# Graph attention on one core: normalisations moved to ScalarE, negated scores with one VectorE instruction per head, another order of the work

## The edit

LayerNorm's application, `(x - mean) * rstd`, moves from VectorE to ScalarE, as `x * rstd + (-mean * rstd)`; GpSimd works out the shift `-mean * rstd` with two more operations of 128x4 elements, for each of the two normalisations. The scale of the query weights changes its sign, so that the scores come out negative; the edge bias changes its sign too, and the place of the maximum is taken by a minimum. In place of one addition over all eight heads (128x1024) and one reduction over them, VectorE runs one `tensor_tensor_reduce` for each head (128x128), which adds the bias, writes the sum and keeps its minimum. ScalarE's exponential then takes `scale=-1.0`, and waits for the eight instructions instead of for the reduction. The order of the operations changes on TensorE, ScalarE, VectorE and the DMA queue, and with it the banks. GpSimd's order is kept.

```diff
--- before.py
+++ after.py
@@ -38,16 +38,17 @@
 TOK = GB * P
 SCALE = 1.0 / float(np.sqrt(HD))
 EPS = 1e-5
-MASKED = -1e30
+MASKED = 1e30
+ABOVE = 3e38
 LAND = RPB * 16
 
 
-UNITS = [("v", 0, 0, 0), ("nt", 0, -2, 1), ("nt", 1, -2, 2), ("proj", 0, -1, 3), ("v", 1, 0, 0),
-         ("mix", 1, -1, 3), ("up", 0, -2, 1), ("up", 1, -2, 2), ("up", 2, -2, 0), ("up", 3, -2, 1),
-         ("proj", 1, -1, 3), ("up", 4, -2, 2), ("up", 5, -2, 0), ("mix", 2, -1, 3), ("up", 6, -2, 1),
-         ("up", 7, -2, 2), ("proj", 2, -1, 3), ("down", 0, -2, 0), ("xt", 0, 1, 1), ("xt", 1, 1, 2),
-         ("mix", 3, -1, 3), ("down", 1, -2, 0), ("proj", 3, -1, 3), ("down", 2, -2, 1), ("down", 3, -2, 2),
-         ("qk", 0, 1, 0), ("qk", 1, 1, 1), ("qk", 2, 1, 2), ("mix", 0, 0, 3), ("qk", 3, 1, 0)]
+UNITS = [("mix", 0, -1, 3), ("nt", 0, -2, 0), ("nt", 1, -2, 1), ("qk", 2, 0, 2), ("qk", 3, 0, 0),
+         ("up", 0, -2, 1), ("proj", 0, -1, 3), ("up", 1, -2, 2), ("v", 1, 0, 0), ("up", 2, -2, 1),
+         ("mix", 1, -1, 3), ("up", 3, -2, 2), ("up", 4, -2, 0), ("proj", 1, -1, 3), ("up", 5, -2, 1),
+         ("up", 6, -2, 2), ("mix", 2, -1, 3), ("up", 7, -2, 0), ("proj", 2, -1, 3), ("xt", 0, 1, 1),
+         ("xt", 1, 1, 2), ("down", 0, -2, 0), ("mix", 3, -1, 3), ("down", 1, -2, 1), ("down", 2, -2, 2),
+         ("proj", 3, -1, 3), ("qk", 0, 1, 0), ("down", 3, -2, 1), ("v", 0, 1, 2), ("qk", 1, 1, 0)]
 PLACE = {(kind, i): at for at, (kind, i, _, _) in enumerate(UNITS)}
 PER_GROUP = {"down": GB, "v": 2, "qk": 4, "up": FC, "xt": DC, "nt": DC, "mix": GB, "proj": GB}
 FIRST, EARLY, LATE = -2, 4, 2
...
@@ -325,6 +333,7 @@
             sp.dma_start(w2_raw, w2.rearrange(chunked, p=P)).then_inc(w2_loaded, 16)
 
             def body(step):
+                fetch_blocks(step, -1, 1)
                 send_blocks(step, -1, 2)
                 load_adj(step, 2)
                 fetch_blocks(step, -1, 2)
@@ -332,13 +341,12 @@
                 fetch_blocks(step, -1, 3)
                 store(step, -2, 0)
                 send_blocks(step, 0, 0)
+                store(step, -2, 1)
                 fetch_blocks(step, 0, 0)
-                store(step, -2, 1)
+                store(step, -2, 2)
                 send_blocks(step, 0, 1)
-                store(step, -2, 2)
+                store(step, -2, 3)
                 load_x(step, 2)
-                store(step, -2, 3)
-                fetch_blocks(step, 0, 1)
 
             steps(sp, groups, body)
 
@@ -535,40 +543,40 @@
                 mm.then_inc(full["down"], 1)
 
             def body(step):
-                values(step, 0, 0)
+                mix(step, -1, 0)
                 flip(step, -2, "nt", 0)
                 flip(step, -2, "nt", 1)
+                query_key(step, 0, 2)
+                query_key(step, 0, 3)
+                up(step, -2, 0)
+                project_out(step, -1, 0)
+                up(step, -2, 1)
+                values(step, 0, 1)
                 score(step, 0, 0)
-                project_out(step, -1, 0)
-                values(step, 0, 1)
+                up(step, -2, 2)
                 mix(step, -1, 1)
-                up(step, -2, 0)
-                up(step, -2, 1)
-                up(step, -2, 2)
                 up(step, -2, 3)
+                up(step, -2, 4)
                 project_out(step, -1, 1)
-                up(step, -2, 4)
                 up(step, -2, 5)
+                up(step, -2, 6)
                 mix(step, -1, 2)
-                up(step, -2, 6)
+                score(step, 0, 1)
                 up(step, -2, 7)
-                score(step, 0, 1)
                 project_out(step, -1, 2)
-                down(step, -2, 0)
                 flip(step, 1, "xt", 0)
                 flip(step, 1, "xt", 1)
+                down(step, -2, 0)
+                score(step, 0, 2)
                 mix(step, -1, 3)
-                score(step, 0, 2)
                 down(step, -2, 1)
+                down(step, -2, 2)
                 project_out(step, -1, 3)
-                down(step, -2, 2)
+                query_key(step, 1, 0)
+                score(step, 0, 3)
                 down(step, -2, 3)
-                score(step, 0, 3)
-                query_key(step, 1, 0)
+                values(step, 1, 0)
                 query_key(step, 1, 1)
-                query_key(step, 1, 2)
-                mix(step, 0, 0)
-                query_key(step, 1, 3)
 
             steps(pe, groups, body)
 
@@ -598,10 +606,10 @@
                 if not step.has(off):
                     return
 
-                act.wait_ge(max_ready, step.through(off, GB, b))
+                act.wait_ge(scores_taken, step.through(off, GB, b))
                 for h in range(half * 4, half * 4 + 4):
                     a = act.activation(soft[:, b % 2, h, :], soft[:, b % 2, h, :], ACT.Exp,
-                                       bias=nmax[:, b % 2, h:h + 1], accum_out=rsum[:, b % 2, h:h + 1])
+                                       bias=nmin[:, b % 2, h:h + 1], scale=-1.0, accum_out=rsum[:, b % 2, h:h + 1])
                 a.then_inc(prob_ready[half], 1)
 
             def attn_hi(step, off, b):
@@ -650,6 +658,26 @@
                     act.wait_ge(wa_loaded[3], 16)
                     act.activation(wa_hi[:, 3, :, :], wa_raw[:, 3, :, :], ACT.Copy).then_inc(hi_made, 1)
 
+            def norm1(step, off, b):
+                if not step.has(off):
+                    return
+                if b == 0:
+                    act.wait_ge(x_rstd, step.through(off, 1, 0))
+                    need(act, full["xt"], step.through(off - 1, DC, DC - 1))
+                act.activation(xhat[:, b, :], xin[:, step.parity_of(off), b, :], ACT.Identity,
+                               scale=rstd1[:, b:b + 1], bias=shift1[:, b:b + 1]).then_inc(xhat_ready, 1)
+
+            def norm2(step, off, b):
+                if not step.has(off):
+                    return
+                if b == 0:
+                    act.wait_ge(n_rstd, step.through(off, 1, 0))
+                    need(act, full["nt"], step.through(off - 1, DC, DC - 1))
+                    if step.at_first(off):
+                        act.wait_ge(lo_made, 7)
+                act.activation(nhat[:, b, :], x1[:, step.parity_of(off), b, :], ACT.Identity,
+                               scale=rstd2[:, b:b + 1], bias=shift2[:, b:b + 1]).then_inc(nhat_ready, 1)
+
             def gelu(step, off, m):
                 if not step.has(off):
                     return
@@ -671,44 +699,52 @@
                 act.activation(hid_hi[:, m, :], hid[:, m % 3, :], ACT.Copy).then_inc(hid_hi_ready, 1)
 
             def body(step):
-                query_key_copy(step, 0, 3)
-                exponential(step, -1, 3, 0)
-                values_copy(step, 0, 0)
+                query_key_copy(step, 0, 1)
+                attn_hi(step, -1, 0)
                 flip_hi(step, -2, "nt", 0)
                 flip_hi(step, -2, "nt", 1)
                 exponential(step, -1, 3, 1)
-                attn_hi(step, -1, 1)
-                values_copy(step, 0, 1)
+                query_key_copy(step, 0, 2)
+                exponential(step, -1, 3, 0)
+                query_key_copy(step, 0, 3)
                 gelu(step, -2, 0)
                 hidden_hi(step, -2, 0)
                 gelu(step, -2, 1)
                 hidden_hi(step, -2, 1)
+                values_copy(step, 0, 1)
                 gelu(step, -2, 2)
+                attn_hi(step, -1, 1)
+                norm1(step, 1, 0)
+                norm1(step, 1, 1)
                 gelu(step, -2, 3)
+                norm1(step, 1, 2)
+                gelu(step, -2, 4)
                 hidden_hi(step, -2, 2)
-                gelu(step, -2, 4)
+                norm1(step, 1, 3)
                 hidden_hi(step, -2, 3)
                 hidden_hi(step, -2, 4)
                 gelu(step, -2, 5)
+                gelu(step, -2, 6)
                 attn_hi(step, -1, 2)
                 hidden_hi(step, -2, 5)
-                gelu(step, -2, 6)
                 hidden_hi(step, -2, 6)
                 gelu(step, -2, 7)
                 hidden_hi(step, -2, 7)
+                flip_hi(step, 1, "xt", 0)
                 exponential(step, 0, 0, 1)
+                flip_hi(step, 1, "xt", 1)
                 exponential(step, 0, 0, 0)
-                flip_hi(step, 1, "xt", 0)
-                flip_hi(step, 1, "xt", 1)
                 attn_hi(step, -1, 3)
                 exponential(step, 0, 1, 0)
                 exponential(step, 0, 1, 1)
+                query_key_copy(step, 1, 0)
                 exponential(step, 0, 2, 1)
                 exponential(step, 0, 2, 0)
-                query_key_copy(step, 1, 0)
-                query_key_copy(step, 1, 1)
-                query_key_copy(step, 1, 2)
-                attn_hi(step, 0, 0)
+                norm2(step, -1, 0)
+                norm2(step, -1, 1)
+                norm2(step, -1, 2)
+                norm2(step, -1, 3)
+                values_copy(step, 1, 0)
```

(132 more changed lines are left out.)

## What the kernel has to compute

```python
def _ln(x, g, b):
    mu = jnp.mean(x, axis=-1, keepdims=True)
    var = jnp.mean((x - mu) ** 2, axis=-1, keepdims=True)
    return (x - mu) * jax.lax.rsqrt(var + EPS) * g + b
# x (128, 128, 256) float32; adj (128, 128, 128) int32; H = 8 heads of HD = 32
nx = _ln(x, ln1_g, ln1_b)
q, k, v = (nx @ w + b for each of wq/bq, wk/bk, wv/bv), split into heads
bias = jnp.where(adj > 0, 0.1 * adj * adj, -jnp.inf)[:, None]
attn = jax.nn.softmax(einsum('bhqd,bhkd->bhqk', q, k) / sqrt(HD) + bias, axis=-1)
out = einsum('bhqk,bhkd->bhqd', attn, v), heads joined again
x1 = x + (out @ wo + bo)
n2 = _ln(x1, ln2_g, ln2_b)
return x1 + gelu(n2 @ w1 + b1) @ w2 + b2        # w1 256 x 1024, w2 1024 x 256
```

## Baseline

| | before |
|---|---|
| median of three runs | 1495.12 us |
| the profiled execution, its own time | 1498.11 us |
| its span in the trace | 1496.3 us |
| TensorE (PE) busy, matmuls | 1382.7 us (92%), 11580 of them |
| VectorE (DVE) busy | 1296.4 us (87%), 2258 instructions |
| ScalarE (ACT) busy | 1026.7 us (69%), 3080 instructions |
| GpSimd (POOL) busy | 529.1 us (35%) |
| ScalarE copy of 128x256 from PSUM (L613), mean of one | 379 ns |
| ScalarE copy of 128x512 from SBUF (L671), mean of one | 629 ns |
| granted TensorE clock, mean | 0.98 of full speed |
| chain that ended last: PE, DVE, ACT, issue, POOL | 54%, 16%, 12%, 12%, 5% |

### Profiler output for the unedited kernel

One profiled execution on the slowest core, in us unless ns is written; L12 is line 12 of the kernel. 1 busy time (PEld: TensorE's weight loads), 2 busy tenths in 40 slices (PEclk: granted clock), 3 DMA queues, 4 the chain that ended last, 5 costly groups with the idle time before them and its releaser, 6 DMA issues.

```text
span 1496.3 us, 33799 instructions
## 1 busy us (share of the span) xinstructions
PE 1382.7 (92%) x11580; PEld 1168.6 (78%) x11580; DVE 1296.4 (87%) x2258; ACT 1026.7 (69%) x3080; POOL 529.1 (35%) x424
## 2 busy tenths in 40 slices
PE   7689999999999999999999999999999999999988
PEld 6567788778788778788778788777778877878867
DVE  4888989899989899898999898999898999898863
ACT  3666777767777766778766677766677776677752
POOL 2344322444332444332344432344432244432210
PEclk9789999999999999999999999999999999999989
DMA  4443334443334343333344333344433444332330
GB/s 141 134 134 121 113 100 132 128 147 119 122 104 127 120 144 129 123 104 121 116 144 133 124 111 108 124 136 139 127 112 98 130 130 147 119 112 99 110 108 25
DMA packets 147255, 180.14 MB, mean 120 GB/s; under 512 B 13584, under 2 KB 130576, under 8 KB 147216
## 3 DMA queue, kind: packets, MB, share of 16 engines
q1 hardware_dynamic: 147216, 179.63, 37.7%
HBM read 95.69 MB, written 83.89 MB: 120 GB/s over the span
## 4 chain that ended last, share of the span: by engine, by line
PE 54%; DVE 16%; ACT 12%; issue 12%; POOL 5%; DVEq 0%; DMA 0%; ACTq 0%; POOLq 0%; SPq 0%
PE work L369 17%; PE work L370 14%; PE work L371 14%; ACT soft L603 6%; DVE wa_raw L816 5%; POOL rstd L1009 4%; PE work L445 4%; DVE soft L804 3%; ACT L603 3%; DVE soft L780 2%; PE work L471 2%; PE area L425 2%; ACT late_memory L661 2%; ACT qk_all L646 1%; DVE x L837 1%
## 5 line engine op out<-in xcount | busy, mean ns | idle before, releaser
L603 ACT ACTIVATE soft<-soft,nmax 128x128 f32<-128x128 f32 x1024 | 396.8, 393 | 102.8 <-DVE nmax L788 102.3
L1006 POOL TENSOR_TENSOR ve<-mv,eps 128x4 f32<-128x4 f32 x64 | 13.8, 216 | 890.8 <-DVE mv L853 812.7
L369 PE MATMUL work<-w_hi,hid_parts 128*128 128x256 f32 x1024 | 289.5, 283 | 0.6 <-DVE res L920 0.6
L371 PE MATMUL work<-w_hi,hid_parts 128*128 128x256 f32 x1024 | 286.6, 280 | 0.0
L370 PE MATMUL work<-w_lo,hid_parts 128*128 128x256 f32 x1024 | 285.8, 279 | 0.0
L646 ACT ACTIVATE qk_all<-work,bqk_col 128x512 f32<-128x512 f32 x128 | 87.7, 687 | 194.5 <-PE work L371 194.5
L909 DVE TENSOR_TENSOR hid_parts<-late_memory,hid_parts 128x512 fp32r<-128x512 f32 x256 | 172.3, 683 | 55.2 <-ACT hid_parts L671 55.2
L369 PE MATMUL work<-nt_hi,w_hi 128*128 128x512 f32 x512 | 209.0, 408 | 1.9 <-DVE nt_lo L899 1.9
L661 ACT ACTIVATE late_memory<-work,b_col 128x512 f32<-128x512 f32 x256 | 174.5, 683 | 52.4 <-PE work L371 50.2
L370 PE MATMUL work<-nt_lo,w_hi 128*128 128x512 f32 x512 | 202.3, 395 | 0.0
L371 PE MATMUL work<-nt_hi,w_lo 128*128 128x512 f32 x512 | 200.7, 392 | 0.0
(11 more groups left out here) (90 smaller groups left out, 3053.6 us busy)
## 6 DMA issues: line engine op xcount, KB each, us to landing
moved_blocks<-wa_raw SPq DMA_DIRECT2D x128, 512.0 KB, 2.6
probt<-moved_blocks SPq DMA_DIRECT2D x512, 128.0 KB, 2.8
xin<-in_x SPq DMA_DIRECT2D x32, 512.0 KB, 4.5
out<-res SPq DMA_DIRECT2D x128, 128.0 KB, 2.3
adj_in<-in_adj SPq DMA_DIRECT2D x32, 256.0 KB, 3.3
res<-in_L_gnn_w SPq DMA_DIRECT2D x1, 1024.0 KB, 10.5
late_memory<-in_L_gnn_w SPq DMA_DIRECT2D x1, 1024.0 KB, 12.2
wa_raw<-in_L_gnn_wq SPq DMA_DIRECT2D x1, 256.0 KB, 3.9
```

What stands on the lines that cost most here:

```text
L369: pe.matmul(o, lhs_hi, rhs_hi, start=first, stop=False)
L371: return pe.matmul(o, lhs_lo, rhs_hi, start=False, stop=last)
L603: a = act.activation(soft[:, b % 2, h, :], soft[:, b % 2, h, :], ACT.Exp, bias=nmax[:, b % 2, h:h + 1], accum_out=rsum[:, b % 2, h:h + 1])
```

## Measured

Run time went down by 4.7%.

The changed kernel takes 1424.5 us (median of four runs, 1422.74 to 1426.19) against 1494.89 us; the ratio is 0.9531, with a 95% interval of 0.9514 to 0.9547. The profiled execution took 1422.74 us and has a span of 1420.9 us. Busy times before and after: TensorE busy 1382.7 and 1358.1 us, VectorE 1296.4 and 1104.2, ScalarE 1026.7 and 1138.8, GpSimd 529.1 and 572.5.

What follows compares the result with a forecast made beforehand. The prediction took TensorE to bound the kernel, with only its idle time to win. Half of 32 x 2.4 = 77 us of waits was expected to go: 1495 - 39 = 1456 us, range 1428 to 1492 us.

Steps and rivals of the forecast that it cites:

- What bounds the kernel: TensorE, busy 188 to 190 of 200 us in steady stretches; its matmuls don't change, so only idle time can go.
- Of 32 x 2.4 = 77 us I expect half to be won: TensorE's waits for `res` (1.55 us) and the `qk_all` bank (0.85 us) a group; predicted gain 39 us.
- The new order of banks: On TensorE, other products separate `qk` and `result` from the products behind them; both waits, 2.4 us a group, should mostly go.
- VectorE's load: Falls 1.5 to 7.5 us a group: normalisations leave (4.7 and about 1.6), while per-head instructions cost 2.1 to 3.6 a graph.
- the longer chain of the second normalisation: Residual, statistics, GpSimd, then ScalarE; it has some 12 us of matmuls to hide behind.
- The way to a slower kernel: Per-head instructions keep VectorE nearly full; late banks, waiting transposes, 2.9 us idle a group, 1511 us; chance of slower 0.12.

## Looking back

### Why the prediction missed: the waits went nearly whole, and the rows of idle time undercount them

The kernel went from 1494.9 to 1424.5 us, 70 us faster; the forecast was 39 us faster, 1456 us, with a range of 1428 to 1492.

**The main cause.** TensorE hardly stands still any more for a PSUM bank (the memory that it writes its results to) that VectorE or ScalarE has yet to empty. Before, it waited 1.55 us a group for `res`, where VectorE adds the perceptron's output, and 0.85 us for ScalarE's copy of queries and keys, `qk_all`; after, 0 and 0.28 us. The new order and banks, which were not tried apart, are enough for this: with them alone, both normalisations on VectorE and two instructions over all heads, the kernel took 1426.2 us, 69 us less. The new arithmetic isn't needed for the measured gain, though by itself, in the old order, it brings 56 us (1439.0 us) by another way: VectorE hands `res` back in time, and only the wait for `qk_all` stays. The two remedies don't add up, since both work on the same idle time.

| order | normalisations on | scores by | us |
|---|---|---|---|
| old | VectorE | two instructions (before) | 1494.9 |
| old | ScalarE | two | 1456.3 |
| old | ScalarE | one for each head | 1439.0 |
| new | VectorE | two | 1426.2 |
| new | VectorE | one for each head | 1464.7 |
| new | ScalarE | two | 1411.8 |
| new | ScalarE | one for each head (after) | 1424.5 |
| new | ScalarE | two, with 15 idle fills a graph | 1427.6 |

"Two" is one addition and one reduction over all eight heads. In the first row other work stands between them, in the others the reduction follows the addition directly. So part of the 39 us of the second row can come from that; it was not tried apart.

**What bounds the kernel** was said to be TensorE, with only its idle time to win: right. In the changed kernel with the two instructions over eight heads put back, every such wait is gone but one of 0.28 us, and a group takes 41.65 us in each of its repetitions, and in the long run of 200 us TensorE is busy 198.6.

**The step that failed** is the size of the gain: "Of 32 x 2.4 = 77 us I expect half to be won". That is 1.2 us a group; groups followed each other at 44.58 us before and at 42.21 us in the mean after, so 2.4 us were won. Half was a discount with no row behind it. The two waits went nearly whole, 1.55 to 0 and 0.85 to 0.28. A new wait for the second normalisation's transposes, 0.4 us a group, took some of it back, so the rows of idle time show 1.7 us won. And 2.4 us a group was itself too small for what there was to win: with the two instructions put back a group took 41.65 us, a difference of 2.93. The rest hid in TensorE's busy time, which fell by 24.6 us for the same 11580 matmuls, 0.8 us a group in the steady stretches, where the granted clock was 1.00 before and after. Matmuls of 512 columns start 0.23 us apart and have rows of 0.39 us, so a start that is up to 0.16 us late shows no idle time, and a longer wait is shown 0.16 us short.

**The new order of banks**, said to put other products between `qk` and the next user of its bank and between `result` and the product behind it: right. With the new order and banks alone no wait for `res` is left, and the one for `qk_all` is 0.28 us. It read the cause from the order of `UNITS`, with a wait for each.

**VectorE's load**, said to fall by 1.5 to 7.5 us a group: it fell by 6.0 ((1296.4 - 1104.2) / 32). Within that, the eight instructions for the heads were put at 2.1 to 3.6 us a graph. They take 1.8 us, since each starts 0.21 us after the one before, read included. The normalisations were put at 0.4 us each on ScalarE; they have rows of 0.59 us and start 0.49 us apart when back to back. TensorE's waits show no cost of that: with them on ScalarE and the two instructions put back, only the wait of 0.28 us is left. That run also bears out that the longer chain of the second normalisation would hide behind matmuls.

**What the forecast didn't have** is what the eight instructions cost by their number. The changed kernel would be 12.7 us faster still (1411.8 us) with the two instructions over eight heads. With the eight, the instruction queue carries 81 packets instead of 17, and at each turn of the loop over two groups VectorE begins late. The two instructions together with 15 fills of one column, which do nothing, gave the same 81 packets, the late start again and 1427.6 us. So it is the length of VectorE's program. How much this costs depends on how much room VectorE has at the turn. With the normalisations back on VectorE the hole of 4.24 us fell where TensorE had no work left, TensorE stood still up to 3.7 us, its granted clock fell to 0.78 in the 10 us behind one such hole, and the kernel took 1464.7 us against 1426.2 with the two instructions. In the changed kernel the new wait came to 1.5 us at most.

**The way to a slower kernel** was said to be that VectorE stays full, hands banks back late and makes the transposes of the second normalisation wait. The load was the wrong reason: at 97% busy, with the new order and banks alone, nothing was held back. The transposes named did wait, once a turn, but for VectorE's late start.

What remains open: why in the old order the heads' instructions bring 17 us over the two (1456.3 to 1439.0). TensorE's time shrinks by a little in several products, and no run isolates why. Nor was it tried whether the changed kernel would lose its hole with another instruction first in the loop.

### What to carry to other kernels

Count an idle row between pipelined instructions as a lower bound, and look for the best distance between like events of successive rounds, not for busy shares: VectorE at 97% delayed nobody in the new order, and at 90% it did in the old one. Where the rows say by name which product waits for which bank, and the change sets them apart, forecast that wait at nearly nothing, not at half, and price the new waits by themselves. Before one instruction is split into many inside a loop, look at the instruction queue of the DMA table: packets that come with each turn went here with a late start of what stands first in the loop.

### What the hardware showed

- **A long loop had instructions loaded anew at every turn.** In the four kernels with 2002 to 2258 VectorE instructions in the run, the instruction queue carried 16 or 17 packets in the whole run; in the four with 3922 or 4178, 81, five of 8 KB for each of 13 turns. At such a turn VectorE stood still for 4.24 us with nothing in the profile to wait for. What length makes the difference was not measured. The Trainium skill, "Runtime: NRT & Kernel Launch", section "Instruction fetch mechanics", says that a taken branch to a target outside the two pages held makes the engine fetch that page before it goes on. The trace agrees in the packets at each turn and the standstill there; it doesn't show the pages.
- **VectorE and GpSimd block each other on some operations.** In the kernel before, the second normalisation's first graph took 2.47 us, where the same form on `xhat` had a mean of 0.40, and ended 0.15 us after GpSimd's addition, which had begun just before it:

```profile
710.27 2.38 POOL L1032 TENSOR_TENSOR x<-xin,bo_rows 128x1024 f32<-128x1024 f32 x1
```

```profile
710.33 2.47 DVE L890 TENSOR_SCALAR late_memory<-x,mv,rstd 128x256 f32<-128x256 f32 x1 [0.91 <-POOL rstd L1009]
```

After the change another instruction stands there, and takes 2.39 us instead of 0.68:

```profile
653.53 2.40 POOL L1053 TENSOR_TENSOR res<-x,b_rows 128x1024 f32<-128x1024 f32 x1
```

```profile
654.10 2.39 DVE L920 TENSOR_TENSOR hid_parts<-late_memory,hid_parts 128x512 fp32r<-128x512 f32 x1
```

So part of the 4.7 us a group that left VectorE with that normalisation was GpSimd's time, and came back: L920 rose from 683 to 850 ns in the mean, 1.3 us a group (167 ns x 8). The other way round, GpSimd's small subtraction (L1009) took 0.20 us 31 times, beside a VectorE addition with one input in PSUM, and 0.73 us 29 times, where L920 had begun just before it:

```profile
651.44 0.68 DVE L920 TENSOR_TENSOR hid_parts<-late_memory,hid_parts 128x512 fp32r<-128x512 f32 x1
```

```profile
651.45 0.73 POOL L1009 TENSOR_TENSOR less<-zeros,mv 128x4 f32<-128x4 f32 x1
```

The Trainium skill, "SBUF — State Buffer", section "Who interferes with whom", says that a VectorE instruction with both inputs in SBUF contends with GpSimd's reads. The trace agrees for L920, whose inputs are both in SBUF. The same section names `tensor_scalar` among the operations that can take the ports shared with GpSimd, in the modes that use both; whether the normalisation ran in such a mode no run here shows.
- **Reading an accumulator costs VectorE less than its row says**: the row is 83 ns, but a head with its read starts every 0.21 us, less than the 0.28 us of the main row alone. ScalarE's read, with a row of 191 ns, overlaps too: its exponentials start 0.39 us apart and have rows of 0.39 us.
